# Attention on one core: scores half a group further ahead, four banks for transposed scores, one for items

## The chip, the cores and the metric

The kernel runs on one core of a Trainium2 chip. Its engines are TensorE (matmuls, PE in the profile; PEld is its weight load), VectorE (DVE), ScalarE (ACT), GpSimd (POOL) and SyncE (SP, which here only starts transfers). The metric is the device time of the whole kernel in microseconds (us).

## What is computed

A decoder layer in fp32 on x of 4 batches x 512 tokens x 256 channels: self attention with 16 heads of 16 channels (a layer norm and an affine layer norm before it), cross attention over a context of the same size with an integer mask, and a mixture of 8 experts, top 2 of them for each token. Cut to the attention:

```python
x = x + z + proj(softmax(q @ k.T / 4) @ v)             # z = layernorm(x); q, k, v from layernorm(z) * scale + bias
scores = where(mask == 0, -1e9, q @ k.T / 4)           # cross: q from layernorm(x), k and v from ctx
x = x + (softmax(scores) @ v) @ Wo.T + bo
x = x + sum_over_top2(w_e * expert_e(x))
```

## The kernel before

`attention` is called twice, for the self stage (`cross` false) and the cross stage (`cross` true); its names have the prefix s or x in the profile. A stage works on one batch of 512 tokens at a time. The 16 heads of a batch are 4 groups (`HG`) of 4 heads, two pairs (`GP`) each. The program of each engine is a prologue, a first group, a loop of 3 rounds of 4 groups (groups 1, 2, 3 of a batch and group 0 of the next), and the last 3 groups. A group is 8 units (`UNITS`): unit u has the keys of tile t = u // 2 and the head pair u % 2.

In each unit TensorE makes, in the order written in `step`:

- **scores** (L565): queries by keys, for a later group, only to find the row maximum. VectorE's `maximum` (L803 self, L800 cross with the mask) reads each from one of 2 banks (`S_BANK`). Before, 16 scores of the next group are spread 3, 3, 3, 3, 2, 2, 0, 0 over the units (`SCORES_IN`). Score s waits until the maximum of score s - 2 is taken.
- **transposed scores** (L577, in the cross stage with the mask added by L580), two in each unit. The row maximum enters through 32 extra rows of `QT`, so ScalarE only takes the exponential (L703, `exponentials`) from one of 3 banks (`C_BANK`). Number c waits for exponential c - 3.
- **weighted values** (L592), one step for each tile of keys, behind units 1, 3, 5, 7, all into one bank (`O_BANK`). At the end of each even group ScalarE takes the output (`take_even`, L711), of each odd one VectorE (`take_odd`, L820, in unit 1 of the group after it), and `normalise` divides by the sums in four parts (L829 to L842).
- **items**: everything else, one bank's worth of matmuls each, in a list by unit (`items`), early (between the two transposed scores) or late (at the unit's end). T transposes the normalised input (L509), K and Q are projections (L519) whose low parts GpSimd splits off (L406), V the values (L529), KD and QD spread a pair of heads for the keys and queries (L536), M turns the row maxima into rows of `QT` (L546), MT turns the mask (L541), OUT is the output projection (L555). ScalarE (`read_item`, L674 to L692) reads T, K, Q, KD, QD and M, VectorE reads V, MT and OUT (L759 to L767). Items alternate between 2 banks (`ITEM_BANK`), and `item_products` waits for the read of the item two back.

Each engine has the same order written out in its own `step`, and executes in that order. VectorE also applies the layer norms of the next batch (`layer_norm_tile`, L227), one tile in each unit of group 1, before T. GpSimd converts the mask of the next batch in group 2 (`convert_mask`), and in the self stage splits expert weights beside all this (`split.cut`). The banks are 2 + 3 + 2 + 1 = 8.

The wait of an item, and the order of a unit on TensorE:

```python
if n[1] >= 2:
    wait_read(pe, (n[0], n[1] - 2))
...
next_scores()
scores_transposed(b, g, u, 0)
for item in early:
    item_products(item, b, n)
next_scores()
scores_transposed(b, g, u, 1)
```

Of the kernel before, what the change touches and what calls it, by code (L numbers as in the profile page):

```python
# [18 lines left out]
TT = S // P  # L19
# [4 lines left out]
HG = H // 4  # L24
# [42 lines left out]
def attention(nc, cross, X, psum, const, dram, load_constants=None, prepare_constants=None, store=None):  # L67
# [14 lines left out]
    SCORES_IN = (3, 3, 3, 3, 2, 2, 0, 0)  # L82
# [6 lines left out]
    S_BANK, C_BANK, ITEM_BANK, O_BANK = 0, 2, 5, 7  # L89

    def items(g, first=False, last=False):

        units = [([], []) for _ in range(UNITS)]

        def put(u, *item, late=False):
            units[u][late].append(item)

        ahead, group = divmod(g + 2, HG)
        if not (last and ahead):
            for i, (at_k, at_q) in enumerate(((2, 3), (5, 6)) if g == 2 else ((0, 1), (2, 5))):
                put(at_k, "KD", ahead, GP * group + i)
                put(at_q, "QD", ahead, GP * group + i, late=(g == 2 and i == 0))
        if not (last and g == HG - 1):
            put(7, "M", *divmod(g + 1, HG))  # L110
        if g == 0 and not first:
            if cross:
                put(2, "MT", 0, TT - 1, late=True)
            put(6, "OUT", -1, 0)
            put(7, "OUT", -1, 1, late=True)
        if g == 1 and not last:
            if cross:
                put(1, "T", 1, 0, late=True)
                put(4, "T", 1, 1, late=True)
            put(5, "T", 1, SRC * KC - 2, late=True)  # L120
            put(6, "T", 1, SRC * KC - 1)
        if g == 2 and not last:
            put(0, "K", 1, 0)
            put(1, "Q", 1, 0)
            put(4, "V", 1, 0, late=True)
            put(5, "V", 1, 1, late=True)
        if g == 3 and not last:
            put(6, "K", 1, 1)
            put(7, "Q", 1, 1, late=True)
            if cross:  # L130
                for t in range(TT - 1):
                    put(2 * t + 2, "MT", 1, t, late=True)
        return units

# [17 lines left out]
    with ExitStack() as ctx:  # L152
# [194 lines left out]
        def bank_of(at):  # L347
            return psum[:, ITEM_BANK + at[1] % 2, :]
# [8 lines left out]
        with nc.Block() as block:  # L357
# [24 lines left out]
            def _(pool):  # L382
# [77 lines left out]
                def step(b, g, n, first, last):  # L460
                    values = (n[0], n[1] - 3)
                    for u, (early, late) in enumerate(items(g, first, last)):
                        if cross and not last and g == 2 and 2 <= u < 2 + TT:

                            if u == 2:
                                pool.wait_ge(mask_in, b * 16 + 32)
                            pool.wait_ge(max_ready, b * (SCORES * HG) + SCORES * HG - SCORES + 4 * (u - 2) + 4)
                            convert_mask(b + 1, u - 2)
                        if u == 6 and g == 2 and not last:
                            add_residual(b + 1)  # L470
                        if u == 5 and g == 3 and not last:
                            wait_read(pool, values)
                            for v in range(3):
                                pool.wait_ge(av_ready, b * NT + 4 * v + 4)
                                place_values(b + 1, v)
                        if u == 5 and g == 0 and not first:
                            pool.wait_ge(av_ready, b * NT)
                            place_values(b, 3)
                        if u == 4 and g % 2 == 0 and not first:
                            split_weighted(b - 1 if g == 0 else b, (g // 2 - 1) % GPAIRS)  # L480
                        for item in early + late:
                            if item[0] in ("T", "K", "Q"):
                                low_part(item, b + 1, n)
                            n = next_item(n)
                        if not cross and u in SPLIT_AT:
                            split.cut(pool, b, len(SPLIT_AT) * g + SPLIT_AT.index(u))
# [6 lines left out]
            def _(pe):  # L493
                ident, ident_b, ident_r = const["ident"], const["ident_b"], const["ident_r"]

                def item_products(item, b, n):
# [3 lines left out]
                    if n[1] >= 2:  # L500
                        wait_read(pe, (n[0], n[1] - 2))
# [58 lines left out]
                def scores(b, g, s):  # L560

                    t, h = s // 4, 4 * g + s % 4
# [5 lines left out]
                def scores_transposed(b, g, u, i):  # L568
# [48 lines left out]
                def step(b, g, n, first, last):  # L617
                    ahead, group = divmod(g + 1, HG)

                    after = 0 if g == 1 or first else len(items((g - 1) % HG, last=last)[-1][1])  # L620
                    for back in (1, 2):
                        wait_read(pe, (n[0], n[1] - after - back))
                    s = 0
                    for u, (early, late) in enumerate(items(g, first, last)):
                        due = 0 if last and ahead else SCORES_IN[u]

                        def next_scores():
                            nonlocal due, s
                            if due:
                                scores(b + ahead, group, s)  # L630
                                due, s = due - 1, s + 1
# [12 lines left out]
                        next_scores()  # L644
# [11 lines left out]
            def _(act):  # L656
# [39 lines left out]
                def exponentials(b, g, u):  # L696
# [3 lines left out]
                    for i in range(2):  # L700
                        c = 2 * (UNITS * g + u) + i
                        act.wait_ge(scoresT_ready, b * TILES + c + 1)
                        act.activation(probsT[:, t % 2, 2 * (u % 2) + i, :], psum[:, C_BANK + c % 3, :],  # L703
# [41 lines left out]
            def _(dve):  # L745
# [47 lines left out]
                def maximum(b, g, s):  # L793
                    bank, out = psum[:, S_BANK + s % 2, :], neg_max[:, g % 2, s // 4, s % 4:s % 4 + 1]
                    if cross and s % 4 == 0:
                        dve.wait_ge(mask_ready, b * TT + s // 4 + 1)
                    dve.wait_ge(scores_ready, b * (SCORES * HG) + SCORES * g + s + 1)
                    if cross:
                        dve.sem_inc(const["vector_waited"], 1)
                        ins = dve.tensor_tensor_reduce(out=bank, in0=bank, in1=mask_bias[:, s // 4, :], scale=-1.0,  # L800
# [54 lines left out]
                def step(b, g, n, first, last):  # L855
                    ahead, group = divmod(g + 1, HG)
                    s = normed = 0
                    if g == 1 and not last:
                        steps = Count(dve, ln_step, b * NORM_STEPS)
                    for u, (early, late) in enumerate(items(g, first, last)):  # L860
                        if u == 3 and g % 2 == 0 and not first:
                            for part in range(4):
                                normalise(b - 1 if g == 0 else b, (g // 2 - 1) % GPAIRS, part)
                                if part < SCORES_IN[u] and not (last and ahead):
                                    maximum(b + ahead, group, s)
                                    s += 1
                        elif not (last and ahead):
                            for _ in range(SCORES_IN[u]):
                                maximum(b + ahead, group, s)
                                s += 1  # L870
                        if u == 1 and g % 2 == 0 and not first:
                            take_odd(b - 1 if g == 0 else b, (g // 2 - 1) % GPAIRS)
                        if not (last and ahead):
                            if g == 1 and not last and normed < LN * TT:
# [1317 lines left out]
```

## Time and profile before

| | |
|---|---|
| Time, median of 3 runs | 2230.17 us (2228.27 to 2231.84) |
| The profiled execution | 2236.02 us, its span 2234.1 us |
| Busy, share of the span | PE 90%, DVE 64%, ACT 51%, POOL 28% |
| Self attention | groups from 61.5 to about 402 us |
| Between the stages | about 402 to 465 us: last outputs, cross prologue |
| Cross attention | groups from 465.6 to about 836 us |
| Router, dispatch and experts | from about 836 us to the end |

A row of the order of time has the start in us, the duration in us, the engine, the line, the operation, output <- inputs and the count; in brackets stands how long the engine was idle before it and what ended that. Matmuls overlap: the record of a 512-column matmul is 0.39 us long at full clock, while the next one can start 0.23 us after it. The stretches' table has, after the length, the busy time of PE, PEld, DVE, ACT and POOL with their instructions, then the clock granted to TensorE (1.00 is 2.4 GHz, 0.5 is 1.2 GHz), the share of the DMA engines and GB/s.

### The profile page before, as it was taken

Reading aid. Unit: us, or ns where it says so; the run is one execution under the profiler, and the core shown is the slowest. Engines: PE = TensorE matmul, PEld = TensorE weight load, DVE = VectorE, ACT = ScalarE, POOL = GpSimd, SP = SyncE. Lnnn points to the kernel's source line nnn. Section 1 sums busy time; section 2 is a strip of 40 time slices with the busy share of each in tenths; the row PEclk is TensorE's granted clock in tenths of the full one; section 3 lists DMA queues with packets and bytes.
Section 4 is the critical chain, followed back from the end, with each engine's and each line's share of the span. In section 5 each row is a group of like instructions: output and inputs, shape, how many; then the busy total and the mean of one; then the engine's idle time right before and its main releaser. Section 6 shows DMA issues by size and latency. Waiting matters only on the chain. (4 is left out here: it accounts for less than half of the span.)

```text
span 2234.1 us, 36712 instructions
## 1 busy us (share of the span) xinstructions
PE 2021.2 (90%) x11546; PEld 1551.9 (69%) x11576; DVE 1427.6 (64%) x2953; ACT 1128.4 (51%) x1606; POOL 633.4 (28%) x623
## 2 busy tenths in 40 slices
PE   3898888589999996889999979999999999999997
PEld 2454454345445435769888858889998889988887
DVE  8666657265666555676656646667676676776774
ACT  4666676456666662322222234456564465654554
POOL 3465455413133104346777400000010000011001
PEclk9999999699999996899999989999999999999998
DMA  2353435300000007643565779899999899998963
GB/s 98 114 170 125 143 113 177 124 1 29 10 19 0 0 1 204 173 124 111 173 188 154 261 296 419 335 371 373 375 377 357 343 379 374 376 359 347 371 251 121
DMA packets 160113, 465.39 MB, mean 208 GB/s; under 512 B 23779, under 2 KB 94178, under 8 KB 130736
## 3 DMA queue, kind: packets, MB, share of 16 engines
q1 hardware_dynamic: 153040, 457.42, 54.8%
q0 software_dynamic: 7008, 7.18, 1.8%
q8 instruction: 31, 0.51, 0.1%
q14 instruction: 34, 0.28, 0.0%
HBM read 379.12 MB, written 87.56 MB: 209 GB/s over the span
## 5 line engine op out<-in xcount | busy, mean ns | idle before, releaser
L1881 PE MATMUL psum<-k_w,k_basis_h 128*128 128x256 f32 (+1 forms) x3040 | 637.1, 308 | 15.5 <-DVE k_basis_l L1958 15.1
L1881 PEld LDWEIGHTS psum<-k_w,k_basis_h 128*128 128x128 f32 x3040 | 493.9, 192 | 48.6 <-DVE k_basis_l L1958 18.3
L1881 PE MATMUL psum<-k_w,k_basis_l 128*128 128x256 f32 (+1 forms) x1520 | 464.5, 306 | 0.0
L1850 ACT ACTIVATE k_square<-k_a,marks 128x1024 f32<-128x1024 f32 x152 | 173.7, 1143 | 386.1 <-DVE k_a L1977 296.4
L1828 POOL DMA_INDIRECT out<-k_Y,k_token x38 | 69.8, 1836 | 899.5 <-DVE k_Y L2025 810.2
L1881 PEld LDWEIGHTS psum<-k_w,k_basis_l 128*128 128x128 f32 x1520 | 291.6, 192 | 12.3
L1958 DVE SCALAR_TENSOR_TENSOR k_basis_l<-k_square,k_basis_h 128x1024 fp32r<-128x1024 f32 x228 | 279.5, 1226 | 7.8
L800 DVE CUSTOM_DVE_ANT_0 psum<-psum,x_mask_bias 128x512 f32<-128x512 f32 x256 | 176.1, 701 | 124.0 <-PE psum L565 119.2
L1853 ACT ACTIVATE k_square<-k_square 128x1024 f32<-128x1024 f32 x228 | 241.9, 1061 | 7.2
L803 DVE TENSOR_REDUCE s_neg_max<-psum 128x1 f32<-128x512 f32 x256 | 168.4, 683 | 100.1 <-PE psum L565 100.1
L1587 ACT ACTIVATE m_hidden<-psum,m_b 128x512 f32<-128x512 f32 x128 | 88.1, 688 | 280.6 <-PE psum L1529 273.3
L1955 DVE TENSOR_SCALAR k_basis_h<-k_square 128x1024 fp32r<-128x1024 f32 x228 | 157.7, 692 | 91.0 <-ACT k_square L1853 81.1
L1881 PE MATMUL psum<-first_w,k_basis_h 128*128 128x512 f32 x608 | 194.9, 402 | 12.7 <-DVE k_basis_l L1958 12.7
L1392 POOL TENSOR_TENSOR c_low<-c_raw,c_high 128x512 fp32r<-128x512 f32 x128 | 168.9, 1320 | 23.6 <-POOL c_high L1389 21.2
L703 ACT ACTIVATE x_probsT<-psum 128x512 f32<-128x512 f32 x256 | 142.1, 600 | 55.6 <-PE psum L580 48.3
L1616 DVE CAST m_hid_h<-m_hidden 128x512 fp32r<-128x512 f32 x128 | 76.8, 600 | 139.5 <-ACT m_hidden L1587 137.4
L703 ACT ACTIVATE s_probsT<-psum 128x512 f32<-128x512 f32 x256 | 140.5, 600 | 41.8 <-PE psum L577 40.9
L1541 PE MATMUL psum<-m_w_h,m_hid_h 128*128 128x256 f32 x512 | 147.5, 288 | 4.0 <-DVE X L1626 3.7
L565 PE MATMUL psum<-KT,s_QT 128*128 128x512 f32 x256 | 116.0, 471 | 37.4 <-DVE s_neg_max L803 31.1
L1541 PE MATMUL psum<-m_w_l,m_hid_h 128*128 128x256 f32 x512 | 145.9, 285 | 0.0
L1541 PE MATMUL psum<-m_w_h,m_hid_l 128*128 128x256 f32 x512 | 145.8, 285 | 0.0
L1881 PEld LDWEIGHTS psum<-first_w,k_basis_h 128*128 128x128 f32 x608 | 115.1, 192 | 40.2 <-issue 13.3
(304 smaller groups left out, 3788.5 us busy)
## 6 DMA issues: line engine op xcount, KB each, us to landing
k_w<-w_split SPq DMA_DIRECT2D x152, 1024.0 KB, 8.3
first_w<-w_split SPq DMA_DIRECT2D x38, 2048.0 KB, 7.9
k_w<-w_split SPq DMA_DIRECT2D x38, 2048.0 KB, 10.5
c_raw<-in_kan_sl_W SPq DMA_DIRECT2D x128, 256.0 KB, 4.2
w_split<-c_high SPq DMA_DIRECT2D x128, 256.0 KB, 2.7
w_split<-c_low SPq DMA_DIRECT2D x128, 256.0 KB, 3.1
listed<-d_blank SPq DMA_DIRECT2D x1, 8712.0 KB, 33.7
first_taken<-listed SPq DMA_DIRECT2D x19, 264.0 KB, 2.7
```

The costliest lines, as they stand in the source:

```text
L565: pe.matmul(psum[:, S_BANK + s % 2, :], QT[:, h // 2, t * P:(t + 1) * P], KT[:, h, :], start=True, stop=True).then_inc(scores_ready, 1)
L703: act.activation(probsT[:, t % 2, 2 * (u % 2) + i, :], psum[:, C_BANK + c % 3, :], ACT.Exp).then_inc(probs_ready, 1)
L800: ins = dve.tensor_tensor_reduce(out=bank, in0=bank, in1=mask_bias[:, s // 4, :], scale=-1.0, scalar=3e38, op0=ALU.add, op1=ALU.min, accum ...
L803: ins = dve.tensor_reduce(out, bank, AX_X, ALU.max, negate=True)
L1392: pool.tensor_tensor(low, raw, high.bitcast(F32), ALU.subtract).then_inc(self.low_ready, 1)
L1541: ins = pe.matmul(out, hid[:, f % 4, at], w[:, f, :],  start=(f == 0 and i == 0 and t % 2 == 0), stop=(f == FC - 1 and i == 2), skip_group ...
L1587: act.activation(hidden[:, f % 2, :], psum[:, f % UP_BANKS, :], ACT.Gelu, bias=b1[:, bass.ds(e, 1), f]).then_inc(gelu_ready, 1)
L1850: ins = act.activation(s, a1[:], ACT.Tanh, bias=const["grid"][:, u:u + 1])
L1853: act.activation(s, s, ACT.Square).then_inc(square_ready, 1)
L1881: ins = pe.matmul(o, x[:, r, q, at], w[:, part, q, :], start=(first and q == 0 and i == 0 and opens), stop=(last and q == 3 and i == 2), s ...
L1955: dve.tensor_scalar(basis_h[:, r], s, -1.0, None, ALU.add).then_inc(basis_high, 1)
L1958: dve.scalar_tensor_tensor(low, wide, 1.0, high.bitcast(F32), ALU.subtract, ALU.subtract).then_inc(basis_ready, 1)
```

## The change

The 16 scores of a group are made two in each unit, eight in the second half of the group two before it and eight in the first half of the group before it. They are ordered by pair (`t, h = s % 8 // 2, ...`), so the first eight need only the first pair's KD and QD. The first group makes 4 in each of its units 0 to 3, and 2 in units 4 to 7. Transposed scores get four banks, items one: each item waits for the read of the one before it. M moves from unit 7 to unit 5, OUT 1 is made early in unit 7, the layer norm tiles stand in units 0 to 3 of group 1 (two in each for self), the parts of `normalise` are spread over units 2 to 4, and GpSimd's mask conversions stand in units 1 to 4 behind the item's low part. At the start of a group TensorE waits only for the items whose results the group needs, and at unit 4 for KD and QD of the first pair two groups ahead.

```diff
-    SCORES_IN = (3, 3, 3, 3, 2, 2, 0, 0)
-    S_BANK, C_BANK, ITEM_BANK, O_BANK = 0, 2, 5, 7
+    S_BANK, C_BANK, C_BANKS, ITEM_BANK, O_BANK = 0, 2, 4, 6, 7
...
-            put(7, "M", *divmod(g + 1, HG))
+            put(5, "M", *divmod(g + 1, HG))
...
-            put(7, "OUT", -1, 1, late=True)
+            put(7, "OUT", -1, 1)
...
+    def scores_in(g, first, last):
+        units = [[] for _ in range(UNITS)]
+        if not (last and g + 1 == HG):
+            begin = 0 if first else SCORES // 2
+            for s in range(begin, SCORES):
+                units[(s - begin) // ((SCORES - begin) // 4)].append((*divmod(g + 1, HG), s))
+        if not (last and g + 2 >= HG):
+            for s in range(SCORES // 2):
+                units[4 + s // 2].append((*divmod(g + 2, HG), s))
+        return units
...
-            return psum[:, ITEM_BANK + at[1] % 2, :]
+            return psum[:, ITEM_BANK, :]
...
-                        if cross and not last and g == 2 and 2 <= u < 2 + TT:
-                            if u == 2:
-                                pool.wait_ge(mask_in, b * 16 + 32)
-                            pool.wait_ge(max_ready, b * (SCORES * HG) + SCORES * HG - SCORES + 4 * (u - 2) + 4)
-                            convert_mask(b + 1, u - 2)
...
+                        if cross and not last and g == 2 and 1 <= u <= TT:
+                            if u == 1:
+                                pool.wait_ge(mask_in, b * 16 + 32)
+                            pool.wait_ge(max_ready, b * (SCORES * HG) + SCORES * HG - SCORES // 2 + 2 * u)
+                            convert_mask(b + 1, u - 1)
...
-                    if n[1] >= 2:
-                        wait_read(pe, (n[0], n[1] - 2))
+                    if n[1] >= 1:
+                        wait_read(pe, (n[0], n[1] - 1))
...
-                    t, h = s // 4, 4 * g + s % 4
+                    t, h = s % 8 // 2, 4 * g + s // 8 * 2 + s % 2
...
-                    if c >= 3:
-                        pe.wait_ge(probs_ready, b * TILES + c - 2)
-                    elif c == 0 and not (isinstance(b, int) and b == 0):
-                        pe.wait_ge(probs_ready, b * TILES)
-                    out_c = psum[:, C_BANK + c % 3, :]
+                    if c >= C_BANKS or not (isinstance(b, int) and b == 0):
+                        pe.wait_ge(probs_ready, b * TILES + c - C_BANKS + 1)
+                    out_c = psum[:, C_BANK + c % C_BANKS, :]
...
-                    after = 0 if g == 1 or first else len(items((g - 1) % HG, last=last)[-1][1])
-                    for back in (1, 2):
-                        wait_read(pe, (n[0], n[1] - after - back))
-                    s = 0
...
+                    if first or g == 1:
+                        for back in (1, 2):
+                            wait_read(pe, (n[0], n[1] - back))
+                    else:
+                        old = (g - 1) % HG
+                        needed = [("M", g)]
+                        if not (last and g == HG - 1):
+                            needed += [("KD", GP * ((g + 1) % HG) + 1), ("QD", GP * ((g + 1) % HG) + 1)]
+                        at, among = zip(*(place(old, last, kind, i) for kind, i in needed))
+                        wait_reads(n, [n[1] - among[0] + i for i in at])
                     for u, (early, late) in enumerate(items(g, first, last)):
-                        due = 0 if last and ahead else SCORES_IN[u]
+                        due = scores_in(g, first, last)[u]
+                        if u == 4 and due:
+                            wait_reads(begun, [begun[1] + new_place(g, first, last, kind) for kind in ("KD", "QD")])
...
+                    parts = {2: (None, None, 0), 3: (None, 1, None, 2), 4: (3,)} if g % 2 == 0 and not first else {}
...
+                        for part in parts.get(u, ()):
+                            if part is None:
+                                next_maximum()
+                            else:
                                 normalise(b - 1 if g == 0 else b, (g // 2 - 1) % GPAIRS, part)
+                        next_maximum(SCORES)
...
-                            if g == 1 and not last and normed < LN * TT:
+                        if g == 1 and u < TT and not last:
+                            for _ in range(LN):
                                 layer_norm_tile(b + 1, normed, steps)
                                 normed += 1
```

## Rows read from the trace of the kernel before

**Rows 1.** Table of stretches, self and cross stage: busy us (instructions) by engine, granted clock.
```profile
61.54:402.20 340.66, 299.54 (x1414) 157.06 (x1414) 210.98 (x367) 230.53 (x407) 176.59 (x181) 0.97 0.43 145
...
465.40:835.70 370.30, 344.20 (x1714) 176.09 (x1748) 219.88 (x607) 238.44 (x420) 79.10 (x65) 1.00 0.03 9
```

**Rows 2.** Waits in 61.5 to 402 us (self stage): total us, times, longest.
```profile
PEld psum L565 <- DVE s_neg_max L803: 87.2, 137, 1.7
```

**Rows 3.** Waits in 465.4 to 835.7 us (cross stage).
```profile
PEld psum L565 <- DVE x_neg_max L800: 66.1, 102, 1.3
```

**Rows 4.** TensorE in order of time, first score of five groups, self stage.
```profile
169.25 0.50 PE L565 MATMUL psum<-KT,s_QT 128*128 128x512 f32 x1 [0.97 <-DVE X L767]
...
191.60 0.80 PE L565 MATMUL psum<-KT,s_QT 128*128 128x512 f32 x1
...
217.92 0.49 PE L565 MATMUL psum<-KT,s_QT 128*128 128x512 f32 x1
...
238.56 0.39 PE L565 MATMUL psum<-KT,s_QT 128*128 128x512 f32 x1
...
261.96 0.49 PE L565 MATMUL psum<-KT,s_QT 128*128 128x512 f32 x1 [0.97 <-DVE X L767]
```

**Rows 5.** TensorE in order of time, first score of five groups, cross stage.
```profile
534.13 0.50 PE L565 MATMUL psum<-KT,x_QT 128*128 128x512 f32 x1
...
558.20 0.40 PE L565 MATMUL psum<-KT,x_QT 128*128 128x512 f32 x1
...
584.22 0.50 PE L565 MATMUL psum<-KT,x_QT 128*128 128x512 f32 x1 [0.97 <-DVE X L767]
...
606.53 0.50 PE L565 MATMUL psum<-KT,x_QT 128*128 128x512 f32 x1
...
633.17 0.50 PE L565 MATMUL psum<-KT,x_QT 128*128 128x512 f32 x1
```

**Rows 6.** Order of time, 160 to 163 us: matmul slots and their readers.
```profile
160.82 0.40 PE L536 MATMUL psum<-s_base_l,select 128*128 128x512 f32 x1
...
161.06 0.40 PE L565 MATMUL psum<-KT,s_QT 128*128 128x512 f32 x1
...
161.26 0.59 ACT L690 CAST s_QT<-psum 128x512 fp32r<-128x512 f32 x1 [1.09 <-PE psum L536]
...
161.50 0.69 DVE L803 TENSOR_REDUCE s_neg_max<-psum 128x1 f32<-128x512 f32 x1 [0.23 <-PE psum L565]
...
161.62 1.07 PE L592 MATMUL psum<-s_probsT,V 128*32 128x512 f32 x8
```

**Rows 7.** Order of time, 150 to 157 us: reads and normalisation.
```profile
152.58 1.26 ACT L687 ACTIVATE KT<-psum,marks 96x512 fp32r<-96x512 f32 x2 [1.23 <-PE psum L536]
...
153.73 1.07 ACT L703 ACTIVATE s_probsT<-psum 128x512 f32<-128x512 f32 x2
...
155.46 0.70 DVE L829 STREAM_TRANSPOSE s_turned<-s_sums 128x512 f32<-128x512 f32 x1
```

**Rows 8.** Order of time, 60 to 62 us: M's read and the score behind it.
```profile
60.47 1.00 ACT L692 CAST s_QT<-psum 32x1024 fp32r<-32x1024 f32 x1 [2.87 <-PE psum L546]
...
61.57 0.47 PE L565 MATMUL psum<-KT,s_QT 128*128 128x512 f32 x1 [1.14 <-ACT s_QT L692]
```

**Rows 9.** TensorE in order of time, 185.7 us: T behind the normalised tiles.
```profile
185.72 0.55 PE L509 MATMUL psum<-ident,s_Z 128*128 128x128 f32 x3 [1.66 <-DVE s_Z L227]
```

**Rows 10.** TensorE in order of time: ends of the self stage's first and last groups.
```profile
78.07 0.49 PE L565 MATMUL psum<-KT,s_QT 128*128 128x512 f32 x1
...
372.30 0.51 PE L565 MATMUL psum<-KT,s_QT 128*128 128x512 f32 x1
...
390.43 0.50 PE L577 MATMUL psum<-s_QT,KT 128*128 128x512 f32 x1
```

**Rows 11.** Order of time, cross prologue: a K matmul, and the first scores.
```profile
428.17 0.63 PE L519 MATMUL psum<-x_source_h,x_wk_h 128*128 128x512 f32 x1
...
444.50 1.05 PE L565 MATMUL psum<-KT,x_QT 128*128 128x512 f32 x2
```

More of the change, by code:

```diff
@@ L133, in items, with place, new_place @@
         return units
+    def scores_in(g, first, last):
[8 more added lines that the diff above has]
+        return units
+    def place(g, last, kind, i):
+        flat = [item for early, late in items(g, last=last) for item in early + late]
+        return [item[0] == kind and item[2] == i for item in flat].index(True), len(flat)
+    def new_place(g, first, last, kind):
+        flat = [item for early, late in items(g, first, last) for item in early + late]
+        return flat.index((kind, (g + 2) // HG, GP * ((g + 2) % HG)))
     prologue = [("T", 0, i) for i in range(SRC * KC)]
@@ L793, in maximum @@
                 def maximum(b, g, s):
[L794 to L796 removed]
+                    bank, out = psum[:, S_BANK + s % 2, :], neg_max[:, g % 2, s % 8 // 2, s // 8 * 2 + s % 2:s // 8 * 2 + s % 2 + 1]
+                    t = s % 8 // 2
+                    if cross and s < SCORES // 2 and s % 2 == 0:
+                        dve.wait_ge(mask_ready, b * TT + t + 1)
                     dve.wait_ge(scores_ready, b * (SCORES * HG) + SCORES * g + s + 1)
@@ L855, in step, with next_maximum @@
                 def step(b, g, n, first, last):
-                    ahead, group = divmod(g + 1, HG)
-                    s = normed = 0
+                    normed = 0
                     if g == 1 and not last:
                         steps = Count(dve, ln_step, b * NORM_STEPS)
+                    parts = {2: (None, None, 0), 3: (None, 1, None, 2), 4: (3,)} if g % 2 == 0 and not first else {}
                     for u, (early, late) in enumerate(items(g, first, last)):
-                        if u == 3 and g % 2 == 0 and not first:
-                            for part in range(4):
-                                normalise(b - 1 if g == 0 else b, (g // 2 - 1) % GPAIRS, part)
[L864 to L870, printed above, removed]
+                        due = scores_in(g, first, last)[u]
+                        def next_maximum(most=1):
+                            for _ in range(min(most, len(due))):
+                                ahead, group, s = due.pop(0)
+                                maximum(b + ahead, group, s)
+                        for part in parts.get(u, ()):
+                            if part is None:
+                                next_maximum()
+                            else:
+                                normalise(b - 1 if g == 0 else b, (g // 2 - 1) % GPAIRS, part)
+                        next_maximum(SCORES)
                         if u == 1 and g % 2 == 0 and not first:
                             take_odd(b - 1 if g == 0 else b, (g // 2 - 1) % GPAIRS)
-                        if not (last and ahead):
-                            if g == 1 and not last and normed < LN * TT:
+                        if g == 1 and u < TT and not last:
+                            for _ in range(LN):
                                 layer_norm_tile(b + 1, normed, steps)
```

22 lines of the change are left out of this document (13 added, 9 removed).

## Prediction

> **What bounds the kernel now.** I read the table of stretches first, then the waits of each attention stage, then the order of time on TensorE. The two attention stages are 340.7 and 370.3 us of the span, and TensorE is the busiest engine in both [rows 1]; what follows them (experts) the diff does not touch, so its time stays. In the self stage TensorE's weight loads for scores waited 87.2 us for a row maximum of VectorE [rows 2], in the cross stage 66.1 us [rows 3]. These are the waits that the change aims at: three scores in each of units 0 to 3, two banks, so a score waits for the maximum two scores back, less than a unit earlier.
>
> The unit of account is a group (8 units). The first score of each group is easy to find. In the self stage groups 1, 2, 3 and 0 take 22.35, 26.32, 20.64 and 23.40 us, 92.7 for a batch [rows 4]. In the cross stage groups 3, 0, 1 and 2 take 24.07, 26.02, 22.31 and 26.64, 99.0 for a batch [rows 5].
>
> How much of that is matmul work? A 512-column matmul takes a slot of 0.24 us (160.82 to 161.06); I use 0.233. A weighted-values step (8 records) occupies about 1.08. After a slot's end ScalarE starts its read 0.20 later (160.82 + 0.24 to 161.26), VectorE too (161.06 to 161.50) [rows 6]. A self group is 32 slots for scores and transposed scores (7.45), 4 weighted-values steps (4.3), 4 KD/QD items of two slots (1.9) and M (0.5): 14.2 us. Cross adds 16 mask matmuls: 17.9. The rest by group, in estimates from these slots: OUT 2.8 in group 0; T 1.0 (cross 2.0) in group 1; K, Q, V 5.6 in group 2; K and Q 2.8 in group 3; four MT 1.4 in the cross stage. A batch is then 69.0 us of work in the self stage and 86.2 in the cross stage, so TensorE stands still or is slowed for 23.7 and 12.9 us of a batch. These two numbers are all that better order can win in a batch.
>
> **The change part by part.** (1) *Two scores a unit, half a group further ahead.* A score now waits for the maximum of the same place one unit earlier. A unit is at least 0.93 us of slots plus half a weighted-values step; VectorE needs 2 x 0.69 [rows 6]. In groups 1 and 3 these waits vanish. In groups 0 and 2 they don't: take_odd and normalise put five VectorE operations of about 0.70 and two short reciprocals, 3.9 us, between the maxima of units 1 to 4 [rows 7]. Stepping through the order by hand, the first score of unit 3 waits about 1.0 (it is queued behind take_odd) and the first of unit 5 about 1.4 (behind parts 2 and 3 of normalise and a maximum): 2.4 to 2.8 a group.
>
> (2) *Four banks for transposed scores.* ScalarE may lag by two units before TensorE waits. Before, its reads of M (1.00) and KD (1.26) pushed it past the three banks now and then; in the new order I find 0.3 us a batch left. The pair of exponentials takes 1.07 [rows 7], M's read 1.00 [rows 8].
>
> (3) *One bank for items.* This is the cost. Each item now waits until the one before it is read, and TensorE stands in order: scores, transposed scores and weighted values queue behind the waiting item, and so do the exponentials that need them. The price of a wait behind a read that starts at once is 0.20 + the read + 0.10 (a read ends at 61.47, TensorE goes on at 61.57 [rows 8]) + about 0.10 for a weight load that can't be prefetched. The reads: KD 1.26 [rows 7], QD 0.59 [rows 6], M 1.00 [rows 8], K, Q and T two passes of at least 0.59, OUT and V about a VectorE pass of 0.69. By pairs of neighbours, in a batch, self / cross:
> - M behind QD1 in the same unit 5 (groups 0, 1, 3), nothing between them: 0.2 + 0.59 + 0.16 = 0.95, 1.6 where ScalarE is behind; behind KD1 in group 2: 1.7. Sum 5.5 / 4.6.
> - QD0 one unit behind KD0, Q behind K: covered by 0.93 (1.4) of slots: 2.9 / 1.0.
> - T next to other items in group 1: 1.4 / 3.3. In the cross stage T0 is read after two exponentials and take_even, and KD1 waits 1.7 for it.
> - KD0 of group 0 behind the late Q of group 3: 1.0 / 0.9. OUT 1 behind OUT 0 and the wait at group 1's start: 1.4 / 0.7 (0.97 now [rows 4]).
> - V beside KD1 and QD1: 1.2 / 0.7. MT behind KD1 and K, cross only: 0 / 3.0.
> - New wait at unit 4 of group 2: QD0 is made at the end of unit 3 and needed at once: 1.0 / 0.6.
>
> (4) *Normalisation tiles in units 0 to 3 of group 1.* T no longer waits for VectorE (1.66 us now [rows 9]); VectorE, and so scores, pay 0.6 back in the self stage.
>
> Stepped through whole, the new groups 1, 2, 3, 0 come to 20.3, 25.5, 19.7, 24.5 = 90.0 in the self stage (2.7 less) and groups 3, 0, 1, 2 to 24.7, 26.3, 24.2, 27.7 = 102.9 in the cross stage (3.9 more). Three rounds lie between the two ends: -8.1 and +11.7.
>
> (5) *Ends of a stage.* The first group 0 now has 24 scores in place of 16; VectorE paces it: 24 x 0.69 plus start and M's wait is 19.3, against 16.5 now. The last group 2 has 8 scores left: 13.4 against 18.1 [rows 10]. The last group 3 gains 0.8 from the fourth bank. Together -2.7, taken for both stages: -5.4.
>
> (6) *Prologue.* In the self stage the item chain is hidden, as VectorE is still busy with statistics when the first scores stand ready; only V0, V1 and M in a row cost 2.0. In the cross stage nothing hides it: four T, K, Q, KD, QD, KD, QD each wait for the read of the one before, while TensorE runs at 1.2 GHz (a 512-column record is 0.63 long where it is 0.40 at full clock). By the chain, the first score moves from 444.50 [rows 11] to about 450.9: +6.4; V0, V1, four MT and M at the end add 4.0. Sum +12.4. Its bounds: 2 (the chain hidden behind mask conversion and maxima) and 16.
>
> GpSimd's queue changes too: each mask conversion stands one unit earlier but behind the item's low part; what waits is MT and the next batch's maxima, two units later, so nothing. SyncE's load of the next mask is released by the last conversion, a unit or so sooner, and has three groups to land: nothing either.
>
> Sum: -8.1 + 11.7 - 5.4 + 12.4 = **+10.6 us**. Against the profiled execution (2236.0) that is 2246.6; against the median of 2230.2 it is 2240.8, forecast 2240.5.
>
> How good is stepping? The same steps for group 3 of the kernel before give 18.7 and 21.9 against 20.64 and 24.07 measured [rows 4, 5]: 2 us too short, from score waits that pile up. If the new groups are short by half a microsecond each, it is 12 us more. If the item waits overlap with waits that are there anyway, it is less. Both ends go into the range.
>
> **The pages.** The rows show reads of 0.59 to 1.26 us that now lie between two items [rows 6, 7]. The Trainium skill, "Perfetto Trace Analysis", section Matmuls, says that independent matmul groups should rotate through different PSUM banks so that one's evacuation overlaps the next one's matmuls. By that rule the fourth bank helps and the single item bank hurts. Were each of the 30 reads of a batch exposed whole, it would cost 8 x 1.26 + 8 x 0.59 + 4 x 1.0 + 6 x 1.18 + 4 x 0.69 = 28.6 us a batch more; by the rows the slots between two items cover more than half of that.
>
> **The rivals.** *A, faster: the item waits are covered.* TensorE is ahead of ScalarE and VectorE when items come, as in the self stage now (87.2 us of waits), and a stop for an item replaces one for a score. Then the self stage gives 5 us a batch, the cross stage is even, the prologue costs 6: -15 - 5.4 + 6 = -14, 2216. For it: both stages have waits to give. Against: the M wait has nothing between its two items. Chance 0.25 for this side. *B, even: covers half.* Cross rounds +5, prologue +8: -8 + 5 - 5.4 + 8 = 0, 2230; chance 0.18. *C, slower by more: the short stops pull TensorE's clock down in the cross stage.* It is granted 1.00 there and 0.97 in the self stage [rows 1], where TensorE is busy for less of the time. At 0.97 the cross stage is 3% of 370 = 11 us longer: 2252. It decides if the stage's waits reach the self stage's 24 us a batch; I expect 17. Chance 0.14. The Trainium skill, "TensorE: Matmul & The Clock Gate", section A second HAM failure mode, tells of a kernel whose bank cycling made short idles and a clock that went up and down. *D, the forecast*, 2240: 0.43.
>
> Faster and slower are told apart from no change at 0.2%, 4.5 us, about what a measurement of this kernel resolves. Faster 0.25, same 0.18, slower 0.57. The range 2216 to 2260 holds A's centre, B, D and C with the short-stepping allowance.
>
> **What would show it.** Self stage shorter by 8 to 12 us, cross stage with its prologue longer by 15 to 25; waits of scores for maxima below a third of 87 and 66; a new wait of TensorE before M of 0.9 to 1.7 us, 30 times; KD1 in the cross group 1 starting 1.7 late; the first cross score 6 us later after the last OUT. I am wrong if the batches of the cross stage are not over 99 us, or if the self batches stay at 92.7.

## The result: 2.3% slower, and the profile after

The changed kernel takes 2282.6 us in the median (2277.6 to 2283.5) where the kernel before takes 2230.7 in the same session: ratio 1.0229, 95% interval 1.0217 to 1.0242. The forecast was 2240.5 with a range up to 2260. The sign was right, the size was not: +52 us in place of +10. The profiled execution has a span of 2281.0 us, 46.9 more than before.

The table of stretches of the changed kernel (columns as in [rows 1]): self stage, cross stage, the rounds of each (first score of the first group 1 to that of the last), and the cross prologue.

```profile
62.99:411.67 348.68, 297.26 (x1420) 155.58 (x1420) 209.63 (x367) 227.31 (x407) 175.02 (x178) 0.97 0.43 140
486.23:881.05 394.82, 347.69 (x1711) 175.41 (x1748) 223.66 (x607) 239.55 (x419) 78.83 (x65) 0.98 0.03 9
85.14:369.58 284.44, 239.51 (x1156) 129.77 (x1153) 172.19 (x304) 181.39 (x324) 144.49 (x146) 0.96 0.40 132
512.57:833.67 321.10, 278.55 (x1394) 145.25 (x1417) 183.52 (x496) 192.32 (x336) 76.93 (x63) 0.98 0.03 10
418.09:486.23 68.14, 39.53 (x141) 25.96 (x141) 23.20 (x82) 19.85 (x33) 26.58 (x21) 0.68 0.20 66
```

The same three last stretches of the kernel before:

```profile
78.07:355.45 277.38, 242.72 (x1152) 131.60 (x1152) 173.42 (x304) 185.16 (x326) 143.59 (x145) 0.96 0.41 137
484.90:782.15 297.25, 276.51 (x1397) 146.08 (x1417) 180.40 (x496) 191.70 (x338) 77.19 (x63) 1.00 0.03 11
409.66:465.62 55.96, 37.59 (x141) 26.16 (x141) 23.14 (x82) 19.50 (x33) 26.50 (x21) 0.67 0.23 80
```

From these, the 46.9 us by the terms of the forecast's sum:

| term | forecast | trace |
|---|---|---|
| (1) to (4), three self rounds | -8.1 | +7.1 (277.4 to 284.4) |
| (1) to (4), three cross rounds | +11.7 | +23.9 (297.3 to 321.1) |
| (5) ends of both stages | -5.4 | +0.9 |
| (6) prologues | +12.4 | +13.6 (self 1.4, cross 68.1 - 56.0 = 12.2) |
| experts | 0 | +1.5 |

In the cross stage the granted clock is 0.98 where it was 1.00. The waits of the changed kernel, self stage, then cross stage (total, times, longest); they answer to [rows 2, 3]:

```profile
PEld psum L583 <- DVE s_neg_max L832: 76.4, 100, 2.8
PE psum L564 <- ACT s_QT L718: 8.1, 11, 0.8
...
PEld psum L583 <- DVE x_neg_max L829: 47.3, 55, 2.5
PE psum L564 <- ACT x_QT L718: 8.1, 11, 0.8
PE psum L564 <- ACT KT L715: 4.3, 3, 1.4
```

The score waits fell only from 87.2 to 76.4 and from 66.1 to 47.3, while M (L564) now waits for the read of QD1 (L718) or KD1 (L715). These totals are of weight loads (PEld), which can wait while matmuls still run: 87.2 us is more than twice the 41.1 in which TensorE had no matmul running in that stage (340.66 - 299.54 [rows 1]). The stops of the matmuls themselves for a maximum, self and cross stage, first of the kernel before, then of the changed one:

```profile
PE psum L565 <- DVE s_neg_max L803: 21.0, 47, 1.2
PE psum L565 <- DVE x_neg_max L800: 19.0, 47, 1.0
...
PE psum L583 <- DVE s_neg_max L832: 17.7, 18, 2.3
PE psum L583 <- DVE x_neg_max L829: 10.5, 15, 2.2
```

They are fewer and longer. TensorE in order of time at one M of the self stage:

```profile
239.07 0.39 PE L554 MATMUL psum<-s_base_h,select 128*128 128x512 f32 x1
239.31 0.40 PE L554 MATMUL psum<-s_base_l,select 128*128 128x512 f32 x1
240.46 0.66 PE L564 MATMUL psum<-ident_r,max_cols 128*128 128x128 f32 x4 [0.75 <-ACT s_QT L718]
240.95 0.44 PE L583 MATMUL psum<-KT,s_QT 128*128 128x512 f32 x1
```

QD1's second matmul issues at 239.31 and takes its slot; M could follow it at 239.55 and starts at 240.46. That is the wait in step (3), 0.91 against 0.95 forecast. In group 2 M waits for KD1's longer read, 1.43.

### The profile page after: what moved, and what is told of

It is laid out like the page before. It is cut to its first block and busy times, and to the rows that moved or that the text cites. A ratio compares the mean times of both kernels' runs of the same rounds, so it can differ in the third digit from the quotient of the medians.

```text
span 2281.0 us, 36803 instructions
## 1 busy us (share of the span) xinstructions
PE 2026.0 (89%) x11543; PEld 1549.9 (68%) x11576; DVE 1426.6 (63%) x2953; ACT 1127.1 (49%) x1606; POOL 633.3 (28%) x623
## 5 line engine op out<-in xcount | busy, mean ns | idle before, releaser
L1913 PE MATMUL psum<-k_w,k_basis_h 128*128 128x256 f32 (+1 forms) x3040 | 638.0, 308 | 15.1 <-DVE k_basis_l L1990 14.8
L1913 PEld LDWEIGHTS psum<-k_w,k_basis_l 128*128 128x128 f32 x1520 | 292.0, 192 | 12.3
L731 ACT ACTIVATE s_probsT<-psum 128x512 f32<-128x512 f32 x256 | 136.4, 605 | 29.9 <-PE psum L593 28.3
L1913 PEld LDWEIGHTS psum<-first_w,k_basis_h 128*128 128x128 f32 x608 | 114.9, 191 | 40.7 <-issue 13.6
L583 PE MATMUL psum<-KT,x_QT 128*128 128x512 f32 x256 | 124.1, 487 | 17.5 <-DVE x_neg_max L829 13.6
```

The source lines that it names most:

```text
L583: pe.matmul(psum[:, S_BANK + s % 2, :], QT[:, h // 2, t * P:(t + 1) * P], KT[:, h, :], start=True, stop=True).then_inc(scores_ready, 1)
L1913: ins = pe.matmul(o, x[:, r, q, at], w[:, part, q, :], start=(first and q == 0 and i == 0 and opens), stop=(last and q == 3 and i == 2), s ...
```

## The experiments

Each ratio to the kernel before is taken with runs of it on the same chip. Its medians there were 2228.9 to 2231.8 us, so a difference between two other kernels that ran on different chips is known to about 3 us.

**Theory 1:** one item bank costs much, and it costs wherever an item is; the new order gains. **Theory 2:** the order itself, or M's place, or the clock, is what costs.

**Two item banks and three transposed-score banks, everything else as changed.** Transposed scores wait as in the kernel before.

```diff
-    S_BANK, C_BANK, C_BANKS, ITEM_BANK, O_BANK = 0, 2, 4, 6, 7
+    S_BANK, C_BANK, C_BANKS, ITEM_BANK, O_BANK = 0, 2, 3, 5, 7
...
-            return psum[:, ITEM_BANK, :]
+            return psum[:, ITEM_BANK + at[1] % 2, :]
...
-                    if n[1] >= 1:
-                        wait_read(pe, (n[0], n[1] - 1))
+                    if n[1] >= 2:
+                        wait_read(pe, (n[0], n[1] - 2))
...
-                    if c >= C_BANKS or not (isinstance(b, int) and b == 0):
-                        pe.wait_ge(probs_ready, b * TILES + c - C_BANKS + 1)
+                    if c >= 3:
+                        pe.wait_ge(probs_ready, b * TILES + c - 2)
+                    elif c == 0 and not (isinstance(b, int) and b == 0):
+                        pe.wait_ge(probs_ready, b * TILES)
```

> The new order of scores, M, OUT, norm tiles and mask, but the old banks: three for transposed scores, two for items (an item waits for the read of the one two back). Theory 1, one bank for items carries the loss: the waits of TensorE for an item's read (about 9 us a batch in the self stage and 11 in the cross stage by the trace of the changed kernel) and the 12 us of the cross prologue go, a few us come back as waits for exponentials: 2205 to 2225 us, faster than before. Rival, the new order itself costs (24 scores in the first group, VectorE late at the loop's start): 2250 or more. Rival, the stops only move to the next engine: as before, 2226 to 2235.

2197.3 us, ratio 0.985 (0.9834 to 0.9867): the split of the banks costs 85.3 us in this order, more than any of the theories had.

**The kernel before with four and one.** The same edit the other way round.

> The kernel before with only the banks changed: four for transposed scores, one for items. Theory 1: the same item waits appear in the old order, and nothing is won by it: 2275 to 2300 us, with the cross prologue about 10 us longer. Rival, one item bank hurts only where M stands beside QD in unit 5: below 2255.

2286.7 us, ratio 1.0249 (1.0232 to 1.0266): the split costs 56.6 us in the old order (2230.1 in the same session), where M does not stand beside QD1. That is theory 1.

**The changed kernel with M back in unit 7.**

```diff
-            put(5, "M", *divmod(g + 1, HG))
+            put(7, "M", *divmod(g + 1, HG))
...
-            put(7, "OUT", -1, 1)
+            put(7, "OUT", -1, 1, late=True)
```

> The changed kernel with M back in unit 7 and OUT 1 late behind it. Theory 1: M's wait for the read just before it (0.75 to 1.43 us, some 30 times) goes, and QD1 has been read long before: 20 to 28 us less than the changed kernel, 2255 to 2263. Rival, M's wait covers another one (maxima, exponentials) that shows in its place: 2275 or more.

2253.0 us (its runs 2245.6 to 2257.6), ratio 1.0097 (1.007 to 1.0124), 29.6 less than the changed kernel: theory 1, a little more than it had.

**Two item banks, and M in unit 7.** Both edits together: what is left of the change is the order of the scores with its waits at the start and in unit 4 of a group, and the places of `normalise`, of the normalisation tiles and of the mask conversions.

> Three transposed-score banks and two item banks with the new order of scores, but M back in unit 7 (and OUT 1 late in unit 7): against the run with M in unit 5 (2197.3 us) it prices M's earlier place when items have two banks, and against before (2230.7) the new order of scores alone. Theory 1 (the new order of scores gains, M's place costs only through the single bank): 2192 to 2203. Theory 2 (M's early place itself brings the gain, since the first transposed scores of a group and the weighted values no longer queue behind it): 2212 to 2232.

2197.6 us, ratio 0.9852 (0.9836 to 0.9868): theory 1. M's place is worth nothing (0.3) with two banks and 29.6 with one. Taken one after the other, the steps from before to the changed kernel are: order -33.1 (2230.7 to 2197.6), split +55.4 (to 2253.0, close to the 56.6 in the old order), M beside QD1 +29.6 (to 2282.6). "Order" stands here for all that this kernel keeps of the change. Its rounds, self and cross:

```profile
82.01:334.63 252.62, 226.07 (x1153) 129.90 (x1152) 174.32 (x305) 180.18 (x325) 142.26 (x142) 1.00 0.45 145
463.86:750.48 286.62, 269.36 (x1417) 146.00 (x1416) 185.21 (x497) 189.21 (x337) 76.87 (x63) 0.99 0.04 12
```

In the self stage the order brings 277.4 down to 252.6 and the clock from 0.96 up to 1.00. Of these 24.8 us some 10.2 are the clock (worked out below) and 5.0 the three waits of T for the normalised tiles, which are gone.

**Two banks for the prologue and the two last OUT items only.**

```diff
         def bank_of(at):
+            if two_banks(at):
+                return psum[:, ITEM_BANK - 1 + (at[1] - (IN_ALL if at[0] else 0)) % 2, :]
             return psum[:, ITEM_BANK, :]
...
-                    if n[1] >= 1:
-                        wait_read(pe, (n[0], n[1] - 1))
+                    back = 2 if two_banks(n) else 1
+                    if n[1] >= back:
+                        wait_read(pe, (n[0], n[1] - back))
```

> The changed kernel with one thing undone: the items of each stage's prologue and the two OUT items at its end go through two banks again (the fourth transposed-score bank is idle there), so an item waits for the reader of the item before the last one. The loops keep one bank. Theory 1 (one bank costs at each item wherever it stands): the cross prologue ran 12.2 us longer in the trace and the OUT items at the end of self 2.1, so 2282.6 falls by 12 to 17 us, to 2266 to 2271. Theory 2 (the prologue is long because its transfers and the low clock set it, whatever the banks): it falls by less than 4 us, 2279 to 2283.

2266.4 us, 16.2 less than the changed kernel: theory 1. From the first OUT matmul to the first cross score it was 34.8 us before (409.66 to 444.50 [rows 11]), 44.2 in the changed kernel (418.09 to 462.25), and here 35.1:

```profile
417.39 0.55 PE L580 MATMUL psum<-s_wo_h,s_OT_h 128*128 128x256 f32 x1 [6.40 <-POOL s_OT_l L451]
...
452.53 0.63 PE L590 MATMUL psum<-KT,x_QT 128*128 128x512 f32 x1
```

**The fourth bank without its freedom.** Each transposed score waits for the exponential three tiles back.

```diff
-                    if c >= C_BANKS or not (isinstance(b, int) and b == 0):
-                        pe.wait_ge(probs_ready, b * TILES + c - C_BANKS + 1)
+                    if c >= 3:
+                        pe.wait_ge(probs_ready, b * TILES + c - 2)
+                    elif not (isinstance(b, int) and b == 0):
+                        pe.wait_ge(probs_ready, b * TILES)
```

> The changed kernel, but each transposed score waits for the exponential three tiles back, as with three banks, though it writes one of four: the fourth bank's freedom alone is taken away. Theory 1 (three banks already covered the exponentials, as forecast 0.3 us a batch): 2283 to 2287. Theory 2 (with one item bank stops bunch up and the fourth bank absorbs some of them): 2292 to 2305.

2298.8 us, 16.2 more: theory 2. Its waits of transposed scores in the self rounds, which the changed kernel does not have there:

```profile
PEld psum L595 <- ACT s_probsT L733: 8.7, 12, 0.8
PE psum L595 <- ACT s_probsT L733: 4.9, 12, 0.5
```

Of the 16.2 us 12.3 lie in the rounds (291.3 against 284.4 and 326.5 against 321.1). So without the fourth bank the single item bank would cost 101.5 us in place of 85.3: one bank gives back a sixth of what it takes.

**A bank for M alone,** one for all other items, three for transposed scores.

```diff
-    S_BANK, C_BANK, C_BANKS, ITEM_BANK, O_BANK = 0, 2, 4, 6, 7
+    S_BANK, C_BANK, C_BANKS, M_BANK, ITEM_BANK, O_BANK = 0, 2, 3, 5, 6, 7
...
+            return psum[:, M_BANK if kind == "M" else ITEM_BANK, :]
...
+                    back = 2 if "M" in (kind, before_it[0]) else 1
```

> The changed order with three transposed-score banks, one bank for M alone and one for all other items: M waits for the item before the last one and the item behind M doesn't wait for M's reader. Theory 1 (every item's wait counts; M's stop is 0.75 us at each of 32 groups and the item behind it waits too): 2245 to 2262, about a third of the 85 us between one and two item banks. Theory 2 (M, which stands among the transposed scores where the engine has nothing ahead of it, carries nearly all of it): 2200 to 2220.

2248.5 us: theory 1 (2245 to 2262). Against the kernel with as much freedom for transposed scores (2298.8) M's neighbourhood (its own wait and that of the item behind it) carries 50.3 of 101.5 us, the other items the rest.

**Where VectorE's loop lies.** At the start of the second and third cross round the changed kernel, and all kernels of the new order but the last two below, show VectorE idle for 2.5 to 2.9 us with nothing that releases it. Order of time on VectorE in the changed kernel, and under it TensorE:

```profile
616.78 0.75 DVE L802 BATCH_NORM_STATS2 x_stats<-X  x2 [0.24 <-DVE X L795]
620.14 0.70 DVE L829 CUSTOM_DVE_ANT_0 psum<-psum,x_mask_bias 128x512 f32<-128x512 f32 x1 [2.61 <-issue]
...
620.96 0.50 PE L583 MATMUL psum<-KT,x_QT 128*128 128x512 f32 x1 [2.17 <-DVE x_neg_max L829]
```

The kernel before goes straight on at this place:

```profile
584.32 0.75 DVE L774 BATCH_NORM_STATS2 x_stats<-X  x2 [0.23 <-DVE X L767]
585.26 0.70 DVE L800 CUSTOM_DVE_ANT_0 psum<-psum,x_mask_bias 128x512 f32<-128x512 f32 x1 [0.20 <-issue]
```

I added 32 instructions that nothing waits for to VectorE's program ahead of the cross loop of the kernel before:

```diff
                 def prepare():
+                    if cross:
+                        for _ in range(32):
+                            dve.sem_inc(const["vector_waited"], 1)
                     for s in range(SCORES):
```

> The kernel before with 32 semaphore increments that nothing waits for added to VectorE's program ahead of the cross loop, as many instructions as the first group 0 of the changed kernel adds to it in about. All kernels with the new order show VectorE idle for 2.6 us, released by nothing, at the start of the second and third round of the cross stage; before doesn't. Theory 1 (where the loop lies in VectorE's program decides whether its start is late): the same idle time shows at the loop's start and the time rises by 3 to 6 us, 2233 to 2237. Theory 2 (it has to do with the order of the loop's own instructions): no such idle time, 2229 to 2232.

2237.4 us, ratio 1.0027 (1.0012 to 1.0041): 5.6 us more, theory 1, and the idle time is there:

```profile
581.18 0.75 DVE L774 BATCH_NORM_STATS2 x_stats<-X  x2 [0.23 <-DVE X L767]
584.64 0.70 DVE L800 CUSTOM_DVE_ANT_0 psum<-psum,x_mask_bias 128x512 f32<-128x512 f32 x1 [2.71 <-issue]
```

TensorE stops for 2.26 and 2.24 us there, and behind both stops its clock falls, where the kernel before keeps 1.00 through all three cross rounds. Stretches of 2 us, columns as in [rows 1], first of the padded kernel, then of the kernel before:

```profile
586.00:588.00 2.00, 1.89 (x4) 1.20 (x5) 1.75 (x6) 0.00 (x0) 0.00 (x0) 0.50 0.00 0
588.00:590.00 2.00, 2.00 (x9) 0.92 (x11) 0.75 (x2) 1.33 (x3) 0.00 (x0) 0.69 0.00 0
...
586.00:588.00 2.00, 1.70 (x8) 1.01 (x8) 1.96 (x7) 1.90 (x4) 0.00 (x0) 1.00 0.00 0
```

The two falls together are 6.8 us at the lower level, an estimated 3.4 us lost. In 484 to 782 us the DMA queue that loads instructions moves 5 packets in the kernel before and 15 in the padded and in the changed kernel:

```profile
q14 instruction: 5, 0.04, 0.0%
```

```profile
q14 instruction: 15, 0.12, 0.1%
```

The kernel before and its padded form have the same instructions in the loop, so here the loop's place in the program decides. The Trainium skill, "Runtime: NRT & Kernel Launch", section Instruction fetch mechanics, says that a taken branch whose target is outside the engine's current window makes it fetch the target by DMA first. The packets agree; that VectorE waits for this fetch is not shown.

The same padding in the kernel with two item banks and M in unit 7:

> The same 32 increments in the kernel with three transposed-score banks, two item banks, new order and M in unit 7 (2197.6 us without them). Theory 1 (the place of the loop in VectorE's program): the 2.6 us at the loop's start change or go, 2192 to 2200. Theory 2 (the order of the loop's own instructions): they stay as they are, 2198 to 2200.

2196.1 us, ratio 0.9843 (0.9821 to 0.9864) against 0.9852 (0.9836 to 0.9868) without: the idle times stay (2.86 and 2.55), as theory 2 says, though 2196.1 lies in the range of theory 1 alone. The two ranges overlap and the intervals of the ratios too, so the time decides nothing; the trace shows only that more padding in front does not cure it.

**Better versions.** With two item banks, two waits of the new order are left that an item's place causes: 0.97 at each group 1 for OUT 1, and 0.75 in each group 2 for QD 0.

```profile
197.15 0.50 PE L583 MATMUL psum<-KT,s_QT 128*128 128x512 f32 x1 [0.75 <-ACT s_QT L720]
...
250.17 0.50 PE L583 MATMUL psum<-KT,s_QT 128*128 128x512 f32 x1 [0.97 <-DVE X L797]
```

First, OUT 1 ahead of M:

```diff
-            put(7, "OUT", -1, 1, late=True)
+            put(6, "OUT", -1, 1, late=True)
```

> Three transposed-score banks, two item banks, the new order of scores, M in unit 7 (2197.6 us as it was), but with OUT 1 moved from the end of unit 7 to the end of unit 6, ahead of M. The start of group 1 then doesn't wait for OUT 1's addition (0.97 us in each of 6 groups). Theory 1 (that wait is on the path): 2190 to 2194. Theory 2 (OUT 0 and OUT 1 in one unit and M's read next to the group's start give the same time back): 2196 to 2200.

2188.3 us, ratio 0.9803 (0.9786 to 0.9819), 9.3 less: theory 1, and more than the waits alone (6 x 0.97 = 5.8). The traces show the rest at VectorE's start of its rounds. It is through with a round sooner, so that most of its late start falls into time in which no score is ready for it. TensorE's stop at the start of the second cross round, without and with OUT 1 moved:

```profile
561.35 0.80 PE L583 MATMUL psum<-KT,x_QT 128*128 128x512 f32 x1 [2.43 <-DVE x_neg_max L831]
```

```profile
558.20 0.50 PE L583 MATMUL psum<-KT,x_QT 128*128 128x512 f32 x1 [1.50 <-DVE x_neg_max L831]
```

At the third it goes from 2.31 to 1.17; the instruction queue still moves 15 packets. The 3.4 us that the cross rounds ran at the lower clock, right behind the stop of 2.43, are gone as well: 5.8 + 2.1 + 1.7 = 9.6. Then QD 0 of group 2 at the front of unit 3:

```diff
-                put(at_q, "QD", ahead, GP * group + i, late=(g == 2 and i == 0))
+                put(at_q, "QD", ahead, GP * group + i, late=False)
```

> The kernel with three transposed-score banks, two item banks, the new order of scores, M in unit 7 and both OUT items in unit 6 (2188.3 us), with QD 0 of group 2 at the front of unit 3 in place of its end, so that the score at the front of unit 4, which waits 0.75 us for QD 0's read, finds it done. Theory 1 (a stop of 0.75 in each of 7 groups 2 is on the path): 2182 to 2186. Theory 2 (QD 0 then waits itself, for ScalarE's read of KD 0 or GpSimd's low part): 2187 to 2191.

2180.8 us, ratio 0.9785 (0.9764 to 0.9806): 2.2% faster than before (1.9 to 2.4), 4.5% faster than the changed kernel. It is 7.5 less than the last one, but on a chip on which the kernel before is 2.9 faster, so the gain is 4.6 to 7.5, which agrees with theory 1. The traces show six such stops of 0.75, not seven; group 2 of the cross rounds goes from 25.45 to 24.46. Its rounds take 248.3 and 277.2 us, both at a granted clock of 1.00:

```profile
83.73:332.00 248.27, 224.35 (x1153) 130.41 (x1152) 173.30 (x306) 180.29 (x325) 141.69 (x142) 1.00 0.44 145
462.87:740.05 277.18, 266.42 (x1417) 145.03 (x1416) 185.05 (x497) 188.88 (x337) 76.87 (x63) 1.00 0.04 12
```

## Why the prediction was wrong

The forecast was +10.6 us, the trace has +46.9. Of the 36.3 between them 15.2 are in the self rounds, 12.2 in the cross rounds, 6.3 in the ends of the stages, 1.2 in the prologues and 1.5 in the experts.

**(1) to (4), the groups.** Stepping was close in a round without a low clock. TensorE in order of time, changed kernel, self stage: the first scores of groups 1, 2, 3, 0 and of the next group 1:

```profile
181.79 0.50 PE L583 MATMUL psum<-KT,s_QT 128*128 128x512 f32 x1 [0.23 <-DVE X L795]
...
202.62 0.50 PE L583 MATMUL psum<-KT,s_QT 128*128 128x512 f32 x1
...
228.69 0.50 PE L583 MATMUL psum<-KT,s_QT 128*128 128x512 f32 x1
...
248.86 0.39 PE L583 MATMUL psum<-KT,s_QT 128*128 128x512 f32 x1
...
273.15 0.49 PE L583 MATMUL psum<-KT,s_QT 128*128 128x512 f32 x1 [0.23 <-DVE X L795]
```

Group 2 is 26.1 (forecast 25.5), group 3 20.2 (19.7), group 0 24.3 (24.5), and group 1 20.8 (20.3): 91.4 against 90.0. But the three rounds take 284.4, not 3 x 90.0. **The step that failed is the comparison "20.3, 25.5, 19.7, 24.5 = 90.0 in the self stage (2.7 less)".** The 90.0 was stepped at full clock, the 92.7 was measured in a stage with a granted clock of 0.96 to 0.97. Summed over stretches of 3 us, 20.5 us of the self rounds run at the lower level (1.2 GHz) before, and 20.5 after too; half of it, 10.2 us, is lost in both (estimated; group 2 of the changed kernel bears it out, with 27.7 and 27.6 us where it holds 3.4 us at the lower level and 26.1 where it holds none). At full clock the rounds before would be 277.4 - 10.2 = 267.2, or 89.1 a batch: the right difference was +2 a batch, not -2.7. Of the miss of 15.2 us in the self rounds 10.2 is this, 3 x 1.4 = 4.2 the stepping, and 0.7 that the measured round of 92.7 was longer than the mean of the three.

In the cross rounds the miss is 12.2 us. The clock is 5.1: none of the rounds ran at the lower level before, 10.2 us after, so an estimated 5.1 is lost. VectorE's late start is another 2 x 2.2 = 4.4 on TensorE. About 2.7 stay with the stepping. Group by group, from group 3 of the first round on: group 3 25.1 (24.7), group 0 26.3 (26.3), group 1 26.5 (24.2, with the 2.2 of the late start), group 2 29.9 (27.7, with 1.7 lost to the low clock).

**(1), scores.** "Below a third of 87 and 66" missed by far: 76.4 us in 100 waits and 47.3 in 55 are left. The stops for items are not the main reason, as with two item banks and M in unit 7 most of it is left, in the self and in the cross stage:

```profile
PEld psum L583 <- DVE s_neg_max L834: 61.7, 82, 2.2
...
PEld psum L583 <- DVE x_neg_max L831: 47.8, 55, 2.7
```

The sign was badly chosen, as these are waits of weight loads. The stops of the matmuls for a maximum are 14.6 us in the three self rounds (16.8 before), 4.9 a batch, where the stepping had 2.4 to 2.8 in each of groups 0 and 2. Their places were wrong: "in groups 1 and 3 these waits vanish" holds for group 3, but group 1 has one of 1.4 in each round; group 0 has 2.2 to 3.0, group 2 only 0.7. The order still takes 33.1 us off the kernel.

**(2), the fourth bank.** "I find 0.3 us a batch left" was of the waits that remain; what the bank takes away was never priced. It is 16.2 us. I take it that a stop for an item lets ScalarE fall behind and then catch up; the rows show only that transposed scores then stop TensorE for 4.9 us in the self rounds, and that the rounds of both stages hold 41.0 us at the lower clock in place of 30.7.

**(3), one item bank.** The kinds were right: M 0.75 to 1.43, KD1 of the cross group 1 late by 1.16 (1.7 forecast). Its terms were 14.4 and 14.8 us a batch. Without the fourth bank's help the rounds of one item bank take (291.3 - 253.6) / 3 = 12.6 and (326.5 - 286.7) / 3 = 13.3 more a batch than those of two. But they hold 41.0 us at the lower clock where those of two hold 3.4, so about 3.1 a batch of this is clock, and the waits themselves came to some 8.6 and 11.0. The forecast's terms, at full clock, were too large, and the clock that it left out made up for most of that: that the totals are close is luck.

**(5), ends.** -5.4 forecast, +0.9 measured. The first groups are +5.6 and +7.1 where 2.8 was forecast: both start with stretches at the lower clock (3.4 and some 4 us, so 1.7 and 2 lost). The last groups 2 are right (13.3 against 13.4 in the self stage).

**(6), prologue.** +13.6 against 12.4, right in size. The first cross score moved by 9.3 rather than 6.4. Undone alone, with the OUT items, it gave 16.2.

**Rivals.** A (item waits covered) and B (half covered) fell with the first two runs: the single item bank costs 56.6 us in the old order and 85.3 in the new. C's mechanism is there: short stops with a low clock behind them. At a stop of the cross stage, M waiting 1.43 us, the clock falls right after (stretches of 2 us, columns as in [rows 1]):

```profile
660.00:662.00 2.00, 1.14 (x4) 0.39 (x3) 1.34 (x3) 0.50 (x1) 1.92 (x2) 1.00 0.00 0
662.00:664.00 2.00, 1.11 (x7) 0.84 (x7) 0.00 (x0) 1.18 (x3) 2.00 (x1) 1.00 0.29 71
664.00:666.00 2.00, 2.00 (x10) 0.20 (x8) 0.76 (x2) 1.68 (x3) 0.19 (x1) 0.53 0.98 365
666.00:668.00 2.00, 2.00 (x14) 1.86 (x11) 0.00 (x0) 0.00 (x0) 0.00 (x0) 0.62 0.23 89
```

It came with the forecast's stops, not in place of them, so its price adds to D. The padded kernel before comes near to a trial of this: the loop is the same, only the stop at its start is longer (2.26 and 2.24 us), and behind both the clock falls. A stop does not always bring it: with one item bank in the old order the cross rounds hold stops of up to 1.0 us and no time at the lower level, and other stops of 1.43 and 2.2 us in the changed kernel pass without it. In the last version the rounds keep 1.00 in both stages. The range was too narrow because C was held as a rival of D and because the stepping, known to be 2 us short in a group of the kernel before, was given half a microsecond.

## What to carry to other kernels

Set a stepped time only against a stepped time, or first take the lost clock out of the measured one: a stage with a granted clock below 1.00 hides microseconds that an estimate at full clock books as gain. When banks are moved from one user to another, price both sides, for each neighbour pair on the smaller side and for the stops that the larger side absorbs; two items with nothing between them want two banks, and where they cannot have them, they want distance (M in unit 7 or in unit 5 differs by 29.6 us with one bank and by 0.3 with two). Change the order and the banks apart: one was worth -33 us, the other +85 in the new order and +57 in the old. And count the stops of matmuls, not the waits of weight loads, when asking what a better order can give.

## What was not expected of the hardware

32 instructions ahead of a loop, which themselves do nothing that is waited for, cost 2.7 us at VectorE's start in each of two rounds, 6.8 us of TensorE at the lower clock behind them, and 0.27% (0.12 to 0.41) of the kernel's time. And removing a wait of less than a microsecond in 6 groups brought 9.3 us, more than the sum of 5.8, as VectorE's late start was partly hidden by it and the mean granted clock of the cross rounds went from 0.99 to 1.00.
